# Second stage of a mixture-of-experts kernel: 28 pairs of tiles with the weights as the stationary operand, then 15 single tiles

**Profiler page.** One profiled execution on the slowest core, in us unless ns is written; L12 is line 12 of the kernel. 1 busy time (PEld: TensorE's weight loads), 2 busy tenths in 40 slices (PEclk: granted clock), 3 DMA queues, 4 the chain that ended last, 5 costly groups with the idle time before them and its releaser, 6 DMA issues.

```text
span 1486.7 us, 53570 instructions
## 1 busy us (share of the span) xinstructions
PE 1410.8 (95%) x15668; PEld 1288.0 (87%) x15669; DVE 1124.9 (76%) x3999; ACT 996.1 (67%) x2482; POOL 833.8 (56%) x1401
## 2 busy tenths in 40 slices
PE   6969999999999999999999998579999999999997
PEld 5858888888888888888888887379999999999997
DVE  3647888888888888888888886468878777787775
ACT  4726777777777777777777775067777776777674
POOL 3514665665666656656656553236666665565554
PEclk9969999999999999999999998589999999999999
DMA  6212464454433433433433321435655555555554
GB/s 189 67 30 73 120 200 136 144 192 131 122 98 96 127 93 99 122 101 90 126 96 106 86 70 55 159 120 149 162 141 151 158 142 145 144 163 142 141 147 111
DMA packets 102009, 183.80 MB, mean 124 GB/s; under 512 B 19393, under 2 KB 61377, under 8 KB 101793
## 3 DMA queue, kind: packets, MB, share of 16 engines
q1 hardware_dynamic: 86272, 164.35, 36.5%
q0 software_dynamic: 15680, 18.76, 7.1%
HBM read 152.63 MB, written 31.13 MB: 124 GB/s over the span
## 4 chain that ended last, share of the span: by engine, by line
PE 84%; DMA 2%; issue 2%; POOL 2%; DVE 1%; ACT 1%; POOLq 1%; DVEq 0%; ACTq 0%; SPq 0%
PE k L412 16%; PE m L412 12%; PE v_p L412 11%; PE y_p L1478 9%; PE up_p L1478 9%; PE gate_p L1478 8%; PE sc L412 5%; PE pt L476 5%; PE v_p L476 4%; PE ht_p L1517 3%; PE m L496 2%; DMA par<-zbuf,gi 2%; PE z_p L1484 1%; POOL gi L1668 1%; POOLq L1667 0%
## 5 line engine op out<-in xcount | busy, mean ns | idle before, releaser
L738 ACT ACTIVATE wd<-wd,nmx 128x257 f32<-128x257 f32 x512 | 255.7, 503 | 31.0 <-DVE nmx L884 26.7
L714 ACT ACTIVATE wd<-v_p 128x512 f32<-128x512 f32 x256 | 152.6, 596 | 163.8 <-PE k L412 136.5
L1305 POOL TENSOR_TENSOR ctx_lo<-wd,ctx_hi 128x516 fp32r<-128x516 f32 x128 | 167.0, 1304 | 130.5 <-ACT ctx_hi L714 130.5
L884 DVE CUSTOM_DVE_ANT_0 wd<-sc,wd 128x257 f32<-128x257 f32 x512 | 191.4, 421 | 63.6 <-PE sc L412 57.3
L1680 POOL DMA_INDIRECT out<-par,oi x71 | 113.5, 1599 | 146.5 <-ACT par L1586 145.9
L412 PE MATMUL k<-ctx_hi,wkh 128*128 128x256 f32 x512 | 159.3, 311 | 1.7 <-POOL ctx_lo L1305 1.4
L1557 ACT ACTIVATE uw_hi<-wu 128x1408 fp32r x71 | 98.3, 1385 | 85.1 <-PE up_p L1478 84.8
L1668 POOL COPY oi<-par 128x4 int32 x71 | 148.1, 2087 | 0.0
L1615 DVE TENSOR_TENSOR uw_lo<-wu,uw_hi 128x1408 fp32r<-128x1408 f32 x71 | 115.4, 1625 | 41.3 <-ACT uw_hi L1557 41.3
L412 PE MATMUL k<-ctx_lo,wkh 128*128 128x256 f32 x512 | 145.3, 284 | 0.0
L1615 DVE TENSOR_TENSOR gw_lo<-wg,gw_hi 128x1408 fp32r<-128x1408 f32 x71 | 115.4, 1625 | 39.2 <-ACT gw_hi L1557 39.2
(11 more groups left out here) (200 smaller groups left out, 4678.8 us busy)
## 6 DMA issues: line engine op xcount, KB each, us to landing
dl<-d_low SPq DMA_DIRECT2D x71, 768.0 KB, 4.4
wd<-in_ctx SPq DMA_DIRECT2D x128, 258.0 KB, 2.7
wd<-in_mask SPq DMA_DIRECT2D x512, 32.1 KB, 1.8
wd<-in_wd SPq DMA_DIRECT2D x24, 256.0 KB
d_high<-wd SPq DMA_DIRECT2D x24, 256.0 KB
d_low<-wd SPq DMA_DIRECT2D x24, 256.0 KB
wd<-d_high SPq DMA_DIRECT2D x8, 768.0 KB, 9.2
wg<-in_wg SPq DMA_DIRECT2D x8, 704.0 KB
```

The lines of the kernel that those rows point to most:

```text
L714: return nc.scalar.activation(out, in_, ACT.Copy, **kw)
L738: nc.scalar.activation(pr[:, g, :], sm[:, g, :], ACT.Exp, bias=nmx[:, g:g + 1], scale=-1.0, accum_out=rsum[:, g:g + 1]).then_inc(exp_done, 1)
L884: V.tensor_tensor_reduce(sm[:, g, :], SC[g][:, 0:S], msk[:, b, :], -1.0, 3.0e38, ALU.add, ALU.min, nmx[:, g:g + 1]).then_inc(max_done, 1)
L1305: G.tensor_tensor(ctx_lo[:, b % 2], ctx[:, b], ctx_hi[:, b % 2].bitcast(F32), ALU.subtract).then_inc(lo_done, 1)
```

**Old kernel.**

- median of the timed executions: 1502.03 us (1501.18 to 1503.05)
- the profiled execution: 1488.71 us, its span 1486.7 us
- TensorE busy in the span: 1410.8 us (95%)
- VectorE busy: 1124.9 us (76%)
- ScalarE busy: 996.1 us (67%)
- GpSimd busy: 833.8 us (56%)
- first gate matmul of the second stage starts: 976.08 us
- TensorE busy from 1000 to 1400 us: 100.00, 98.34, 97.65, 97.73 us per 100 us
- ScalarE busy in the same four stretches: 72.44, 71.40, 69.59, 69.86 us
- ScalarE split of one weight, 1408 elements a row: 1385 ns each, 71 of each weight
- VectorE split of one weight, 1408 elements a row: 1625 ns each
- scatter with addition, issue to landing: 3.8 us (median)

**Reference program.**

```python
x = x + _L0_xattn_ref(_layernorm(x, axis=-1), ctx_1024, mask, ...)      # B=128, Q=32, 257 context rows, D=256
x = x + _L0_attn_ref(_layernorm(x, axis=-1), ...)                       # scan
x = x + _L0_ffn_ref(_layernorm(x, axis=-1), w_router, w_gate, w_up, w_down)

# _L0_ffn_ref: T = 4096 tokens, H = 256, INTER = 704, 8 experts, top 2
logits = xf @ w_router.T
top_w, sel = jax.lax.top_k(logits, 2)
top_w = jax.nn.softmax(top_w, axis=-1)
gates = zeros((T, 8)).at[arange(T)[:, None], sel].add(top_w)
for e in range(8):
    h = jax.nn.silu(xf @ w_gate[e]) * (xf @ w_up[e])
    out = out + gates[:, e:e + 1] * (h @ w_down[e])
```

**Patch.** The first 56 tiles of the second stage become 28 pairs, each of two tiles of one expert; 15 single tiles follow and run by the old scheme. In a pair the 256 token rows are the moving operand and a weight chunk of 128 columns is stationary, so that h comes out transposed and is not transposed again. A pair's 704 hidden columns are five full chunks (6 matmuls of 256 columns for gate, 6 for up) and one chunk of 64, whose gate and up columns stand side by side in one stationary operand (6 matmuls). The last 64 rows of h have their high part on rows 0 to 63 and their low part on rows 64 to 127, against a copy of the down weights' high part on both halves, so the last down chunk has two matmuls in place of three. The split gate and up weights of a pair have one buffer (`w2`); chunks 0 and 1 (`a`) are split ahead, the others (`b`) once the pair before is through. ScalarE and VectorE work chunk by chunk; their loop bodies end behind the splits for the next pair (`early`, `high_a`, `low_a`). The plan has 25 steps in place of 10, and one copy in DRAM is added for the doubled rows.

```diff
-assert NSLOT % 2 == 1
+NPAIR = (TOK * TOPK // P - E) // 2
+NSLOT = (TOK * TOPK + E * (P - 1)) // P - 2 * NPAIR
+NTILE = NPAIR + NSLOT
+assert NSLOT % 2 == 1 and NPAIR % 2 == 0 and NTILE <= P and 2 * FL == P
 PIECE = 2 * D
...
+            tile(4 + PIECES)
+            sp.wait_ge(raw_out, 32 * PIECES)
+            last_chunk = d_high.rearrange("p (e c d) -> p e c d", e=E, c=FC)[:, :, FC - 1, :]
+            sp.dma_start(last_chunk[FL:P], last_chunk[0:FL]).then_inc(twin_out, 16)
+            for i in range(5 + PIECES, NT):
...
-        PLAN = 10
+        PLAN = 25
...
+        F2 = 2 * P
+        FULL = FC - 1
+        GU = 2 * FULL * P + 2 * FL
...
+        G2, Y2, Z2 = [ALL[:, k, :] for k in range(3)], [ALL[:, 3 + k, 0:D] for k in range(2)], ALL[:, 5, :]
+        GB, UB = ALL[:, 0:2, :], ALL[:, 6:8, :]
+        HB, YB, ZB = [ALL[:, 2, :], ALL[:, 3, :]], ALL[:, 4, :], ALL[:, 5, :]
...
+        def pairs(eng, body):
+            body(0, 0)
+            body(1, 1)
+            with eng.Fori(2, NPAIR - 2, 2) as p:
+                body(p, 0)
+                body(p + 1, 1)
+            body(NPAIR - 2, 0)
+            body(NPAIR - 1, 1)
...
+        def full_chunks(w, e, side, first, last):
+            raw = w[:, bass.ds(e, 1), :, first * P:last * P].rearrange("p o c (k n) -> p (o c) k n", n=P)
+            halves = [h[:, :, 2 * first * P:2 * last * P].rearrange("p c (k s n) -> p c k s n", s=2, n=P)[:, :, :, side, :]
+                      for h in w2]
+            return raw, halves
+        def short_chunk(w, e, side):
+            o = 2 * FULL * P + side * FL
+            return (w[:, bass.ds(e, 1), :, FULL * P:F].rearrange("p o c n -> p (o c) n"), [h[:, :, o:o + FL] for h in w2])
+        def slot(s, k):
+            return 2 * s + k if k < 2 else k + 2
+        def rows_of(k):
+            return slice(0, FL if k == FULL else P)
+        def low_place(s, k):
+            if k == FULL:
+                return hT2[0][FL:P, slot(s, k), :]
+            return hT2[1][:, slot(s, k), :]
...
+            def load_pair(p):
+                e = nc.sync.value_load(pair_expert(p), min_val=0, max_val=E - 1)
+                at_least(sp, yp_ready, 2 * p)
+                sp.dma_start(flat(dl2).bitcast(F32).unsqueeze(1),
+                             d_low.rearrange("p (e n) -> p e n", e=E)[:, bass.ds(e, 1)]).then_inc(dl2_in, 16)
...
+            def turn_pair(p, s):
+                pe.wait_ge(zg_in[s], 32 * (turn(p, s) + 1))
+                at_least(pe, z_done, p)
+                for a in range(NH):
+                    for h in range(2):
+                        o = a * F2 + h * P
+                        last = nc.tensor.transpose(Z2[:, o:o + P], zg2[:, s, h, a * P:(a + 1) * P], ident)
+                last.then_inc(z_ready, 1)
...
+            def chunk(p, s, k):
+                if k == 0:
+                    pe.wait_ge(z_done, p + 1)
+                    pe.wait_ge(a_low, SPLIT_A * (p + 1))
+                if k == 2:
+                    pe.wait_ge(b_low, SPLIT_B * p + 2)
+                if k == FULL:
+                    pe.wait_ge(b_low, SPLIT_B * (p + 1))
+                at_least(pe, hf_done, FC * p + k - 2)
+                (zh, zl), (wh, wl) = zT2[s], w2
+                for side in range(1 if k == FULL else 2):
+                    o = 2 * k * P + side * P
+                    for c in range(NH):
+                        for j, (w, z) in enumerate(((wh, zh), (wh, zl), (wl, zh))):
+                            last = mm(G2[k % 3][:, side * F2:(side + 1) * F2], w[:, c, o:o + P], z[:, c, :],
+                                      c == 0 and j == 0, c == NH - 1 and j == 2)
+                last.then_inc(gu_ready, 1)
+            def down_pair(p, s):
+                e = nc.tensor.value_load(pair_expert(p), min_val=0, max_val=E - 1)
+                pe.wait_ge(h_low, FC * (p + 1))
+                pe.wait_ge(dl2_in, 16 * (p + 1))
+                for h in range(2):
+                    at_least(pe, yp_done, 2 * p + h - 1)
+                    for c in range(FC):
+                        hh, hl = (x[:, slot(s, c), h * P:(h + 1) * P] for x in hT2)
+                        wh, wl = wd[:, bass.ds(e, 1), c, :].rearrange("p o n -> p (o n)"), dl2[:, c, :]
+                        terms = ((hh, wh), (hh, wl), (hl, wh))[:2 if c == FULL else 3]
+                        for j, (a, b) in enumerate(terms):
+                            last = mm(Y2[h], a, b, c == 0 and j == 0, c == FULL and j == 1)
+                    last.then_inc(yp_ready, 1)
+            def body2(p, s):
+                chunk(p, s, 0)
+                chunk(p, s, 1)
+                if not (isinstance(p, int) and p == 0):
+                    down_pair(p - 1, 1 - s)
+                if final(p):
+                    turn_z(0, 0)
+                else:
+                    turn_pair(p + 1, 1 - s)
+                for k in range(2, FC):
+                    chunk(p, s, k)
...
+            turn_pair(0, 0)
             pe.wait_ge(wd_in, 16 * E)
+            pairs(pe, body2)
+            down_pair(NPAIR - 1, 1)
+            pe.wait_ge(info_done, 2)
             pe.wait_ge(blank, 1)
...
+            def high_a(p):
+                e = nc.scalar.value_load(pair_expert(p), min_val=0, max_val=E - 1)
+                if not (isinstance(p, int) and p == 0):
+                    act.wait_ge(gu_ready, FC * p - FC + 2)
+                for side, w in enumerate((wg, wu)):
+                    raw, halves = full_chunks(w, e, side, 0, 2)
+                    high(halves[0], raw, a_high)
+            def high_b(p, e, side):
+                at_least(act, gu_ready, FC * p)
+                raw, halves = full_chunks((wg, wu)[side], e, side, 2, FULL)
+                high(halves[0], raw, b_high)
+            def high_short(p, e):
+                at_least(act, gu_ready, FC * p)
+                for side, w in enumerate((wg, wu)):
+                    raw, halves = short_chunk(w, e, side)
+                    high(halves[0], raw, b_high)
+            def high_z(p, s):
+                act.wait_ge(z_ready, p + 1)
+                if not (isinstance(p, int) and p < 2):
+                    act.wait_ge(gu_ready, FC * (p - 1))
+                high(flat(zT2[s][0]), Z2, z_high)
+            def silu2(p, k):
+                r = rows_of(k)
+                act.wait_ge(gu_ready, FC * p + k + 1)
+                at_least(act, hf_done, FC * p + k)
+                nc.scalar.activation(sg2[r, :], G2[k % 3][r, 0:F2], ACT.Silu).then_inc(sg_done, 1)
+            def high_h(p, s, k):
+                r = rows_of(k)
+                act.wait_ge(hf_done, FC * p + k + 1)
+                if k < 2:
+                    if not (isinstance(p, int) and p < 2):
+                        act.wait_ge(yp_ready, 2 * p - 2)
+                else:
+                    at_least(act, yp_ready, 2 * p)
+                high(hT2[0][r, slot(s, k), :], hf[k % 2][r, :], h_high)
+            def take_y2(p, s, h):
+                act.wait_ge(yp_ready, 2 * p + h + 1)
+                act.wait_ge(oi_done, p + 1)
+                if not (isinstance(p, int) and p == 0):
+                    act.wait_ge(y_out, 16 * (2 * p + h - 1))
+                nc.scalar.activation(yb2[:, h, :], Y2[h], ACT.Copy, scale=oi[:, s, h, 2:3].bitcast(F32)
+                                     ).then_inc(yp_done, 1)
+            def early(p, s):
+                e = nc.scalar.value_load(pair_expert(p), min_val=0, max_val=E - 1)
+                high_b(p, e, 0)
+                silu2(p, 0)
+                high_b(p, e, 1)
+                high_h(p, s, 0)
+                silu2(p, 1)
+                high_short(p, e)
+                high_h(p, s, 1)
+                if not final(p):
+                    high_a(p + 1)
+            def body2(p, s):
+                if not (isinstance(p, int) and p == 0):
+                    take_y2(p - 1, 1 - s, 0)
+                    take_y2(p - 1, 1 - s, 1)
+                if final(p):
+                    take_z(0, 0)
+                else:
+                    high_z(p + 1, 1 - s)
+                for k in (2, 3):
+                    silu2(p, k)
+                    high_h(p, s, k)
+                silu2(p, 4)
+                silu2(p, FULL)
+                high_h(p, s, 4)
+                high_h(p, s, FULL)
+                if not final(p):
+                    early(p + 1, 1 - s)
...
+            high_a(0)
+            high_z(0, 0)
+            early(0, 0)
+            pairs(act, body2)
+            act.wait_ge(info_done, 2)
             split_gate(0, 0)
-            take_z(0, 0)
             split_up(0)
+            take_y2(NPAIR - 1, 1, 0)
+            take_y2(NPAIR - 1, 1, 1)
...
+            def gate_up2(p, k):
+                r = rows_of(k)
+                dve.wait_ge(sg_done, FC * p + k + 1)
+                at_least(dve, h_low, FC * p + k - 1)
+                up_at = G2[k % 3][FL:P, 0:F2] if k == FULL else G2[k % 3][:, F2:2 * F2]
```

(178 more changed lines are left out.)

201 lines of the change are left out of this document (113 added, 88 removed).

**Outcome.** The kernel now needs 1.8% less time.

The kernel after takes 1475.5 us (median of 4, 1474.4 to 1475.7) against 1502.4 us before: a ratio of 0.9818 with a 95% interval of 0.9804 to 0.9832, or 27 us less. The forecast was 1468 us, range 1455 to 1486.

The account below looks back on a forecast made before the run. TensorE was taken to set the second stage's pace, with ScalarE's round stretching pairs to near 12.5 us. Terms: 39 + 4 - 5 - 4 = 34 us less, giving 1468 us, range 1455 to 1486.

Parts of the forecast that it names:

- TensorE's work in a pair, 12.3 us against 13.74: Second stage: TensorE sets the pace; a pair's matmuls and four transposes save 1.4 us a pair, 39 us over 28 pairs.
- the twelve transposes of h that go: Pairs, TensorE: dropping them saves 1.3 us a pair.
- gate and up at 7.85 us against 7.70: Pairs, TensorE: 66 gate and up matmuls of 256 columns at 0.119 us; this part gains nothing.
- The pair settles near 12.5: Second stage: ScalarE's round of 12.3 to 12.8 us stretches the pair, taking back 4 to 6 us.
- ScalarE's round: Pairs: about 9.4 us of ScalarE work, alternating with VectorE; with waits estimated at 12.3 to 12.8 us.
- The way to the other side: Pairs: ScalarE/VectorE chain or GpSimd's scatters exceed 14 us, TensorE waits; chance of slower by over 0.2%: 0.04.
- The 1513 us given for a pair of 14.3 us: Kernel time stated for the slower case, TensorE waiting in each pair: about 1513 us.
- Waits of TensorE for gathered rows, 4 us won: Second stage: of 7.5 us of such waits perhaps 4 go, since pairs gather further ahead.
- Seam and start, 4 us: Given back: last chunk's chain laid bare between pairs and single tiles, about 2 us; second gather and longer plan, 2 us.

Follow-up runs that it names:

- second trace of the kernel before: The kernel before, unchanged, run and profiled once more: 1501.7 us beside 1501.9 us of its reference, ratio 1.0002, span 1499.5 us.

**Why the prediction was right, and which term was mis-sized.**

The outcome: 27 us less (1502.4 to 1475.5 us), all in the second stage, which went from 506.4 us to 480.1 us from its first gate matmul to the end. The main cause is that TensorE, which sets the pace there, has less work: the transposes of h are gone, and a pair of tiles takes 12.86 us where two tiles took 13.74. TensorE's own work in a pair is 12.33 us. Of the 0.53 us above that, GpSimd's serial round costs 0.38 (with its order changed the pair took 12.48 us); what holds the other 0.15 is open.

- **TensorE's work in a pair, 12.3 us against 13.74.** Right. Where nothing held it back, the trace shows 12.35 to 12.4 us for 100 matmuls and four transposes, in every second pair of the run in which GpSimd gathered between its two scatters, and with two matmuls more 12.16 + 0.44 us without a gap.
- **Which part of the change brings it.** The prediction put 1.3 of the 1.4 us a pair on the twelve transposes of h that go, and gate and up at 7.85 us against 7.70. The traces agree: no transposes of h, and 7.91 us for the 66 matmuls in the run with three matmuls on 128 rows in the last chunk (8.13 in a slower pair of the kernel as it stands, where they are held back). The stacked last chunk brings nothing as the kernel stands: with three matmuls on 128 rows in its place, the upper 64 rows of h zero, the kernel took 1474.7 us against 1475.5. That the transposes alone bring the gain was not run by itself; it follows from TensorE's instructions in the two traces.
- **"The pair settles near 12.5", by ScalarE's round.** The prediction took ScalarE's round, its work of 9.4 us and its waits for VectorE, as what stretches the pair, and let that take back 4 to 6 us. This is the step that failed, in size and in its cause. The mean is 12.86 us, so that 28 x 0.53 = 15 us were given back. ScalarE was busy 8.5 us a pair (187.59 us over 22 pairs), and at 12.86 us it and VectorE are not the limit: with GpSimd's order changed alone, the same work ran at 12.48 us a pair. What holds it is GpSimd, which starts a scatter, stands idle 3 us until it has landed, starts the second, and only then gathers for a later pair and copies the owners (for each row its place in the output and its weight) that the next copy-out needs. The round is 12.96 us long in a slower pair, ScalarE's copy-out of the down product waits 0.5 us for the owners in 14 of 22 pairs, and its next silus come later by that. With the owners copied first and the gathers put between the two scatters, the wait was gone and the kernel took 1466.0 us; which of the two moves does it was not run apart. That the pair then took 12.48 us does not bear the forecast out: whether ScalarE's round sets that pace was not tried.
- **The way to the other side.** The prediction also named what could make the kernel slower, a round of ScalarE's chain or of GpSimd's two serial scatters, and priced the pair at over 14 us. GpSimd was the right place; its round came to 13 us, which costs part of the gain and not all of it. It should have been a term of the sum: the landing of a scatter (3.8 us in the table of before), its issue of 1.6 us and the gather's of 1.0 were known. The 1513 us given for a pair of 14.3 us is a slip in the sum: 28 x 0.56 = 15.7 us more, 4 us of waits less and 4 us of seams make 1518.
- **Waits of TensorE for gathered rows, 4 us won.** The second trace of the kernel before has three of these waits in the first 56 tiles, 0.65, 0.60 and 2.17 us, 3.4 us together; in the pairs there are none. Right. Beside these waits the first 56 tiles had another 3 us over 6.87 each, 1.8 of it in the first tile, which the prediction did not count.
- **Seam and start, 4 us.** The prediction had 2 us for the change from pairs to single tiles and 2 us for a longer start. At the change 2.8 us lie between the last chunk and the last down product (1351.71 to 1354.53), and TensorE waits another 1.2 us ahead of the first single tile's transposes of h: 4.0 us. From the start of reading the slot table, which lists the rows of each tile, to the first gate matmul it is 12.1 us against 11.3: 0.8 us. Together 4.8 us. The sum is near, but by luck: the change cost twice its forecast and the start less than half.

The sum with the measured terms: the first 56 tiles took 391.1 us, 384.7 for 28 times two tiles of 13.74 us and 6.4 of waits and slow first tiles; the pairs took 365.2 us, 360.1 for 28 of 12.86 us and 5.1 of start and change. That is 25.9 us, and the 15 single tiles with the end are 0.4 us shorter.

So the direction, the range and the count of TensorE's work held. The forecast of 34 us was 7 us too much: the pairs gave back some 10 us more than it had, mostly by GpSimd's round, which was not in the sum, and some 3 us that it had not counted made up for part of that.

The first trace of the kernel before had a span of 1486.7 us, so that the change looked like 13 us. The same kernel profiled again had 1499.5 us; one loop tile of the first stage takes 28.1 us there, as in the kernel after, and took 27.4 us in the first trace. The copy for the doubled rows, put alone into the kernel before, took 1502.3 us beside 1501.9, so it does not slow the first stage.

The Trainium skill, DMA: Bandwidth & Descriptors, section Rules for kernel authors, says to wait for the earlier DMA's semaphore where an accumulating DMA stands beside another access of the same bytes. So the wait between two scatters was kept in every run here; only what GpSimd does during it was changed. No run here leaves the wait out, so none shows what the page states.

**What to carry to other kernels.**

When the engine that sets the pace gets faster, add up the round of every engine that feeds it, landings of transfers included, and not only its busy time: GpSimd was busy half the time (146.55 of 282.31 us) and still held TensorE back by 0.38 us a pair. Between two transfers that must follow each other, place work that is independent of them. And when a trace's span and the timed runs differ by 1%, profile again before comparing stages.

**What the hardware showed that was not expected.**

- A change between matmuls of 64 and of 128 rows cost 0.18 to 0.19 us on TensorE; four a pair made the kernel 15 us slower than the same matmuls on 128 rows with zeros (1489.5 against 1474.7 us).
- The first stage of the same kernel showed two forms, 27.4 us a loop tile in one trace and 28.1 in another, as in every other run here. They differ by 0.8 us at one group of SyncE's loads; the cause is open.
- 56 more matmuls, 6.7 us of TensorE's time, left the kernel at the same time (1474.7 against 1475.5 us), although TensorE was busy in 98.7% of the stretch (278.75 of 282.31 us).
